# Second attention of a four-block decoder: scores from bf16 three-part stacks instead of f32 head-masked keys

## What was changed

Rotated queries and keys are each split by POOL into three bf16 parts (high, middle, low). The sync engine stores the parts in DRAM and reads them back as stacks of 72 rows a head: 3 turns of 3 parts of 8 dimensions, queries in the order 0,1,2 each turn and keys turned on by one, so one bf16 matmul over 72 rows sums all nine products of parts. A unit's scores are four such matmuls of 128 columns in place of one f32 matmul of 512. The head mask and the masked keys are gone. Score banks are two instead of three, banks for turned probabilities two instead of one. A stack slot holds 16 heads (four units), and there are three slots. Rotary and routing steps are moved to other units.

```diff
-                done(pe, A.kblk_ready, s, t)
-                before = t - 3 if t >= 3 else max(i for i in range(A.n - 3, A.n) if i % 3 == t) - A.n
-                done(pe, A.p_ready, s, before)
-                mm(S_BANKS[t % 3], q_t[:, hf, b * P:(b + 1) * P],
-                   s_kblk[:, t % KB_RING, :, :].rearrange("p h k -> p (h k)")).then_inc(A.s_mm.sem, 1)
+                if t % NB == 0:
+                    turn, slot = divmod((s * A.n + t) // NB, len(l1_slots))
+                    done(pe, stack_in[slot], turn, 127)
+                done(pe, A.p_ready, s, t - 2)
+                for j in range(NB):
+                    q, k = A.stacks(s, t, j)
+                    last = mm(S_PAIR[t % 2][:, j * P:(j + 1) * P], q, k)
+                last.then_inc(A.s_mm.sem, 1)
...
-                done(pe, A.pt_ready, s, u - 1)
+                done(pe, A.pt_ready[u % 2], s, u // 2 - 1)
...
-                    last = nc.tensor.transpose(B6[:, j * P:(j + 1) * P], n_p[:, u % 4, j, :], ident[:])
+                    last = nc.tensor.transpose(T_PAIR[u % 2][:, j * P:(j + 1) * P], n_p[:, u % 4, j, :], ident[:])
...
+    def split_pool(pool, body, j):
+
+        link = Chain(pool, L1.split_chain, body, 6 * j)
+        done(pool, parts_out, 2 * body + j - 1, 255)
...
+        for i in range(2):
+            done(pool, rope_ready, body, 2 * j + i)
+            link(nc.gpsimd.tensor_copy(parts[i][0], x[i]))
+            link(nc.gpsimd.tensor_tensor(out=rest[i], in0=x[i], in1=parts[i][0], op=ALU.subtract))
+            link(nc.gpsimd.tensor_copy(parts[i][1], rest[i]))
+            nc.gpsimd.tensor_tensor(out=parts[i][2], in0=rest[i], in1=parts[i][1], op=ALU.subtract).then_inc(L1.split_ready.sem, 1)
+
+    def rope_pool(pool):
+        def beside(S, t):
+            if S.new and t == 2:
+                split_pool(pool, S.s, 1)
+            if S.ahead and t == 17:
+                split_pool(pool, S.s + 1, 0)
...
+    def stacks_sp(sp):
+        for half in range(2 * NS):
+            body, j = divmod(half, 2)
+            for i in range(2):
+                done(sp, L1.split_ready, body, 2 * j + i)
+                for x in range(2):
+                    for r in range(4):
+                        sp.dma_start(parts_dram[half, i, :, :, 4 * x + r, :, :].rearrange("u a h c -> h u a c"),
+                                     l1_parts[i][64 * x + r:64 * x + 64:4, :, :, :]).then_inc(parts_out.sem, 16)
+            done(sp, parts_out, half, 255)
+            for unit in range(4):
+                slot = (4 * half + unit) % len(l1_slots)
+                if 4 * half + unit >= len(l1_slots):
+                    body, last = divmod((4 * half + unit - len(l1_slots)) * NB + NB - 1, L1.n)
+                    done(sp, L1.s_mm, body, last)
+                part = parts_dram[half, :, unit].rearrange("i a r h c -> i a r (h c)")
+                for i, turn, first, n in STACK_RUNS:
+                    row = 8 * (PARTS * turn + (first if i == 0 else (first - turn) % PARTS))
+                    sp.dma_start(l1_slots[slot][row:row + 8 * n, i, :, :].rearrange("p h c -> p (h c)"),
+                                 part[i, first:first + n].rearrange("a r c -> (a r) c")).then_inc(stack_in[slot].sem, 16)
...
-            if S.ahead and t in (20, 23):
-                if t == 20:
+            if S.ahead and t in (16, 17):
+                if t == 16:
                     done(pe, xnt_ready, S.n, 1)
...
-            if S.ahead and 12 <= t < 12 + ANGLE_STEPS:
+            if S.ahead and 12 <= t < 12 + ANGLE_STEPS // 2:
                 if t == 12:
                     links[:] = [Chain(dve, rope_chain, S.s + 1)]
-                rope_angles_dve(dve, S.s + 1, t - 12, links[0])
-            if S.ahead and t in (21, 24):
-                rope_qk_dve(dve, S.s + 1, 0, (t - 21) // 3, False, links[0])
+                for i in range(2):
+                    rope_angles_dve(dve, S.s + 1, 2 * (t - 12) + i, links[0])
+            if S.ahead and t in (17, 18):
+                rope_qk_dve(dve, S.s + 1, 0, t - 17, links[0])
```

More of the change, by code:

```diff
@@ L867, in __init__ @@
             self.n, self.late = TB * self.groups, O_LAG + 1
-            self.units = TB * KD
-            self.needs_qk, self.needs_v = {}, {}
+            self.needs_v = {}
             self.tail_t = tail_t
@@ L872, in __init__ @@
             self.chain = signal("attn_chain", TB)
-            self.kblk_ready = signal("narrow_kblk_ready", n)
+            self.split_ready = signal("narrow_kblk_ready", 2 * KD)
+            self.split_chain = signal("wide_rk_ready", 3 * 2 * KD)
             self.s_mm = signal("attn_s_mm", n)
             self.negm_ready = signal("attn_negm_ready", n)
+            self.pt_tr = signal("attn_pt_tr", n)
+            self.pt_ready = [signal("attn_pt_ready", n // 2), signal("attn_pn_ready", n // 2)]
             self.p_ready = signal("attn_p_ready", n)
-            self.pt_tr = signal("attn_pt_tr", n)
-            self.pt_ready = signal("attn_pt_ready", n)
             self.o_mm = signal("attn_o_mm", n)
@@ L887, in last_of, with stacks @@
             return u // self.groups if u % self.groups == self.groups - 1 else None
+        def stacks(self, s, u, j):
+            slot = l1_slots[(s * self.n + u) // NB % len(l1_slots)]
+            head = u % NB * NB + j
+            return slot[:, 0, head, :], slot[:, 1, head, :]
     P_LAG = 3
@@ L893, in _build @@
     OUT_AT = O_LAG + 1
-    KB_RING, KB_AHEAD = 4, 3
-    s_kblk = tile(WK, 3072, KB_RING * W).rearrange("p (n h k) -> p n h k", n=KB_RING, h=NB)
+    S_PAIR, T_PAIR = (B4, B5), (B6, B3)
+    PARTS = 3
+    STACK = PARTS * PARTS * 8
     n_on = tile(WK, 5120, 512).rearrange("p (n d) -> p n d", n=2)
@@ L900, in slim_out, with slim_pe @@
         return (B7, Y[1])[blk % 2]
-    def slim_pe(pe, S, q_t, v_flat, o_t, beside):
+    def slim_pe(pe, S, v_flat, o_t, beside):
         A, s = S.A, S.s
@@ L913, in slim_pe @@
             if S.new:
-                c, r, b, hf = place(A, t)
-                done(pe, A.kblk_ready, s, t)
-                before = t - 3 if t >= 3 else max(i for i in range(A.n - 3, A.n) if i % 3 == t) - A.n
-                done(pe, A.p_ready, s, before)
-                mm(S_BANKS[t % 3], q_t[:, hf, b * P:(b + 1) * P],
-                   s_kblk[:, t % KB_RING, :, :].rearrange("p h k -> p (h k)")).then_inc(A.s_mm.sem, 1)
+                if t % NB == 0:
[6 more added lines that the diff above has]
+                last.then_inc(A.s_mm.sem, 1)
             u = t - P_LAG
@@ L929, in slim_pe @@
                 blk, g = u // A.groups, u % A.groups
-                done(pe, A.pt_ready, s, u)
+                done(pe, A.pt_ready[u % 2], s, u // 2)
                 if u in A.needs_v:
@@ L987, in slim_act @@
                 done(act, A.o_mm, s, u - 2)
-                nc.scalar.activation(n_pt[:, u % 2, :], B6, ACT.Copy).then_inc(A.pt_ready.sem, 1)
+                nc.scalar.activation(n_pt[:, u % 2, :], T_PAIR[u % 2], ACT.Copy).then_inc(A.pt_ready[u % 2].sem, 1)
             if S.new:
@@ L993, in slim_act @@
                 for j in range(NB):
-                    last = nc.scalar.activation(n_p[:, i, j, :], S_BANKS[t % 3][:, j * P:(j + 1) * P], ACT.Exp,
+                    last = nc.scalar.activation(n_p[:, i, j, :], S_PAIR[t % 2][:, j * P:(j + 1) * P], ACT.Exp,
                                                 bias=n_negm[:, i, j:j + 1])
@@ L1019, in slim_dve @@
                 done(dve, A.p_ready, s, t - 4)
-                nc.vector.tensor_reduce(n_negm[:, t % 4, 0:NB], S_BANKS[t % 3].rearrange("p (h k) -> p h k", h=NB), AX.X, ALU.max,
+                nc.vector.tensor_reduce(n_negm[:, t % 4, 0:NB], S_PAIR[t % 2].rearrange("p (h k) -> p h k", h=NB), AX.X, ALU.max,
                                         negate=True).then_inc(A.negm_ready.sem, 1)
@@ L1025, in slim_dve @@
                 done(dve, A.o_mm, s, u - 2)
-                nc.vector.tensor_copy(n_pt[:, u % 2, :], B6).then_inc(A.pt_ready.sem, 1)
+                nc.vector.tensor_copy(n_pt[:, u % 2, :], T_PAIR[u % 2]).then_inc(A.pt_ready[u % 2].sem, 1)
             if S.tail and t - A.tail_t in (0, 1):
@@ L1033, in slim_dve, with slim_pool @@
             beside(S, t)
-    def slim_pool(pool, S, k_t, head_sel, beside):
+    def slim_pool(pool, S, beside):
         A, s = S.A, S.s
[L1038 to L1050, removed]
         for t in S.steps:
[L1052 to L1055, removed]
             if S.tail and t - A.tail_t == 2:
@@ L1083, in _build @@
     l1_v = tile(R1, 0, TB * L1H * l1_vw).rearrange("p (t h d) -> p t h d", t=TB, h=L1H)
+    l1_slots = [tile(x, o, 2048)[0:STACK, :].bitcast(BF16).rearrange("p (x h c) -> p x h c", x=2, h=L1H // 2)
+                for x, o in ((WK, 3072), (R2, 1536), (R2, 3584))]
+    l1_parts = [tile(R1, 1280 + 768 * i, 768).bitcast(BF16).rearrange("p (u a c) -> p u a c", a=PARTS, u=4) for i in range(2)]
+    l1_rest = [tile(x, o, 512).rearrange("p (u c) -> p u c", u=4) for x, o in ((R1, 2816), (R2, 5632))]
```

(69 more changed lines are left out.)

## What the kernel has to compute

```
# 32 heads of 8 dimensions; 128 queries and 128 keys in each of the 16 tiles
q = rope((x @ Wq).reshape(b, n, 32, 8), pos)
k = rope(k.reshape(b, ctx_n, 32, 8), pos);  v = v.reshape(b, ctx_n, 32, 8)
logits = einsum('bqhd,bkhd->bhqk', q, k) / sqrt(8)
attn = einsum('bhqk,bkhd->bqhd', softmax(logits), v)
out = attn @ Wout + bout
```

## Baseline

| | |
|---|---|
| median of the timed runs | 2448.9 us |
| profiled execution, its own time | 2458.52 us |
| its span in the profile | 2456.8 us |
| PE busy | 2119.4 us (86%) |
| DVE busy | 1296.4 us (53%) |
| ACT busy | 1101.3 us (45%) |
| POOL busy | 965.7 us (39%) |
| the masked keys on POOL (line 1043), 128 times | 134.5 us busy, 1055 ns each |
| the units of the second attention | from 512 to 897 us |

### Profiler output for the unedited kernel

The page is one execution under the profiler, slowest core; times in us unless marked ns, Lnnn a source line. Parts: engine busy times, 40 slices in busy tenths (PEclk is TensorE's granted clock), DMA queues, the critical chain, the costliest instruction groups (busy, mean ns, idle before and its releaser), DMA issues.

```text
span 2456.8 us, 37250 instructions
## 1 busy us (share of the span) xinstructions
PE 2119.4 (86%) x11277; PEld 1472.5 (60%) x11277; DVE 1296.4 (53%) x3542; ACT 1101.3 (45%) x3317; POOL 965.7 (39%) x879
## 2 busy tenths in 40 slices
PE   6999999879999987978999999988999777884682
PEld 4666666846666664645666656644666456663672
DVE  2545545456667554345555555424333587884233
ACT  4444544335555554335666555432333255551230
POOL 1212211024343443543443545322455511556674
PEclk9999999989999998999999999999999888997896
DMA  9999500200000031660000000044566514324698
GB/s 352 358 351 346 156 1 1 70 1 1 1 19 1 19 89 46 103 153 1 1 1 1 26 12 26 12 143 115 101 103 103 123 29 109 106 85 121 152 182 193
DMA packets 223564, 233.91 MB, mean 95 GB/s; under 512 B 35803, under 2 KB 215267, under 8 KB 222604
## 3 DMA queue, kind: packets, MB, share of 16 engines
q1 hardware_dynamic: 186124, 183.40, 25.1%
q0 software_dynamic: 37248, 48.14, 10.9%
HBM read 95.60 MB, written 143.85 MB: 97 GB/s over the span
## 4 chain that ended last, share of the span: by engine, by line
PE 31%; DVE 7%; issue 6%; DMA 4%; POOL 3%; ACT 2%; SPq 2%; POOLq 0%; DVEq 0%; ACTq 0%
PE ps L135 25%; DMA moe_sum<-xn,work 1%; POOL f_rows L3021 1%; PE ps L584 1%; PE ps L610 1%; PE ps L1897 1%; PE ps L1912 1%; DMA work<-f_rows 1%; POOL moe_sum L3118 1%; DMA moe_sum<-work 1%; PE ps L436 1%; POOL rk L467 0%; ACT work L665 0%; SPq L2991 0%; PE ps L1662 0%
## 5 line engine op out<-in xcount | busy, mean ns | idle before, releaser
L135 PE MATMUL ps<-weights,work 128*128 128x126 f32 (+6 forms) x3188 | 623.4, 331 | 15.8 <-ACT weights L2627 12.0
L135 PEld LDWEIGHTS ps<-weights,work 128*128 128x128 f32 (+2 forms) x3188 | 449.1, 194 | 66.1 <-issue 25.9
L135 PE MATMUL ps<-work,weights 128*128 128x512 f32 (+3 forms) x1408 | 482.6, 467 | 3.2 <-ACT work L674 3.2
L135 PE MATMUL ps<-xn_T,weights 128*128 128x512 f32 (+5 forms) x960 | 364.1, 513 | 19.8 <-DVE qvar L729 8.3
L135 PEld LDWEIGHTS ps<-work,weights 128*128 128x128 f32 (+2 forms) x1408 | 212.9, 185 | 86.4 <-issue 75.3
L1975 POOL DMA_INDIRECT f_sum<-work x120 | 185.4, 1545 | 182.5 <-ACT work L1936 143.9
L749 POOL TENSOR_TENSOR work<-work,rinv 128x512 f32<-128x512 f32 x128 | 133.5, 1043 | 299.2 <-DVE rinv L700 277.0
L135 PEld LDWEIGHTS ps<-xn_T,weights 128*128 128x128 f32 (+3 forms) x960 | 152.0, 192 | 118.4 <-issue 96.8
L1043 POOL TENSOR_TENSOR work<-weights,head_sel 128x512 f32<-128x512 f32 x128 | 134.5, 1055 | 209.4 <-PE ps L135 183.7
L994 ACT ACTIVATE work<-ps,n_negm 128x128 f32<-128x128 f32 x512 | 145.6, 374 | 119.9 <-DVE n_negm L1020 114.3
L3021 POOL DMA_INDIRECT f_rows<-ctx,weights x128 | 125.4, 980 | 148.3 <-DVEq L3110 97.2
(11 more groups left out here) (335 smaller groups left out, 3568.2 us busy)
## 6 DMA issues: line engine op xcount, KB each, us to landing
f_rows<-weights SPq DMA_DIRECT2D x25, 2176.0 KB, 19.6
work<-f_rows SPq DMA_DIRECT2D x120, 136.0 KB, 2.5
weights<-in_L_ffn_gate_up_proj SPq DMA_DIRECT2D x29, 384.0 KB, 4.7
f_rows<-weights SPq DMA_DIRECT2D x4, 2592.0 KB, 25.4
work<-f_rows SPq DMA_DIRECT2D x64, 162.0 KB, 3.5
f_sum<-weights SPq DMA_DIRECT2D x4, 2176.0 KB, 16.4
weights<-in_L_ffn_W SPq DMA_DIRECT2D x96, 88.0 KB
moe_sum<-weights SPq DMA_DIRECT2D x3, 2176.0 KB, 18.1
```

The costliest lines, as they stand in the source:

```text
L135: return nc.tensor.matmul(out, lhsT, rhs, start=start, stop=stop, skip_group_check=True)
```

## A guess before measuring

The prediction took TensorE to bound the second attention: 64 us gained, less 20 of waits on VectorE, less 15 of later start, is 29, so 2449 less 29 gives 2420 us, 8 in 10 between 2375 and 2452.

## Measured

The edit saved 1.4% of the run time.

The changed kernel took 2417.1 us (median of 4 runs, 2413.93 to 2421.77) against 2452.88 us for the kernel before in the same session: ratio 0.9861, 95% interval 0.9839 to 0.9884, so 36 us faster, 1.4%. The profiled execution's span went from 2456.8 to 2419.9 us.

The account below looks back on a forecast made before the run.

Parts of the forecast that it names:

- The scores: Score matmuls of the second attention: four bf16 matmuls at 0.1 us each give TensorE back 64 us over four bodies.
- VectorE's share: Inside the bodies: VectorE's extra work falls in fewer units, so new waits on VectorE, 5 us a body, 20 in all.
- the banks: Score banks of the second attention: only two ahead of VectorE, counted within the 20 us of new waits on VectorE.
- GpSimd's masked keys: Masked keys made by GpSimd: off the path, so their removal brings nothing.
- The start: Before the stage's first scores: split, stores and loads delay it by 4 plus 5 plus 5, some 15 us once.
- Later halves hidden: Stores and loads of later halves: hidden by a lead of more than ten units, over 20 us.

## Looking back

### Why the prediction was right

The prediction said 2420 us and faster; it was 2417.1 us. Its frame held: TensorE gains in every plain unit, VectorE's crowded units keep part of that, the start of the stage comes later, and nothing waits for stacks afterwards. That the sum came within 3 us is partly luck. The gains were put too low, 64 us for the scores that were 81 at most, and nothing for the masked keys that were some 12; the loss inside the stage was put too low as well, 20 us against some 40, by difference; the start was right with 15. The stage and its start then give 81 plus 12 less 40 less 15, 38 us, where 29 was forecast.

The main cause of the outcome: the four scores of a unit hold TensorE 0.22 us where one f32 matmul held it about 0.85, so a plain unit went from 2.19 to 1.56 us. Over 128 units that would be 81 us; the stage gave 53.0 us, its start took 15.3 back, and 37.7 us were left at its end.

**The scores (64 us forecast).** The prediction took 0.1 us for a bf16 matmul of 128 columns, from f32 passes of 126 columns at 0.13 us with their weight load. Issuing the four scores twice moved the next instruction by 0.22 us, 0.055 us each, so the gain of a plain unit was 0.63 us and not 0.5. The Trainium skill, "TensorE: Matmul & The Clock Gate", section "Back-to-back issue gap", has the number of columns over 2.4 plus 2.5 ns for an isolated matmul at the full clock, 56 ns for 128 columns, and about 81 ns sustained with weight loads. The runs here agree with the first figure.

**VectorE's share (20 us forecast as new waits).** The prediction expected new waits because VectorE's extra work falls in fewer units. The new waits came, and part of them for this reason. TensorE's waits in the stage of the kernel before, from 514 to 891 us (what waits, what for, us in total, times, longest):

```profile
PE ps L925 <- DVE work L1026: 15.3, 12, 1.9
PE ps L224 <- DVE xn L253: 8.7, 4, 2.6
PE ps L925 <- ACT work L988: 4.6, 2, 4.0
```

and in that of the changed one, from 529 to 853 us, without its first wait for a stack:

```profile
PE ps L135 <- DVE work L1035: 20.5, 17, 2.8
...
PE ps L224 <- DVE xn L253: 11.0, 4, 3.2
PE ps L135 <- ACT work L1003: 5.8, 5, 3.0
PE ps L135 <- DVE weights L1184: 3.7, 3, 1.2
```

Waiting for VectorE went from 24.0 to 35.2 us, 11 more where 20 was forecast, and all waits from 28.6 to 41.0. With rotation, angles, values and routing put back in their old units, the stage without its border steps took 295.8 us instead of 309.6: the denser schedule cost about 14 us, if the waits at the borders gave the other engines no time to catch up. Spreading only the six angle steps out again gave 1.7, so most of it lies with the other work that was moved; which part of it is not shown. Where work was moved, a stretch of units says little about the scores. In the second body the 8 units from 12 to 19 went from 27.3 to 28.2 us with the change and to 21.6 with the work in its old units, 1 to 2 us of that through the faster norm. The 5 units from 7 to 11, where nothing was moved, went from 16.5 to 13.3, the whole gain of a plain unit each; the 7 from 0 to 6 only from 22.0 to 20.2, 0.26 us each, as VectorE is the one awaited there. Much of this waiting was there before: giving ScalarE VectorE's turn of the copies in the crowded units saved 22.7 us in the stage of the kernel before and 21.8 us in that of the changed one. Of the banks it was right to fear little: with three score banks and one for the turned probabilities the stage took 5.4 us more, not less.

**The clock.** The prediction left it out. After TensorE has waited it runs at the lower of its two levels for some microseconds. Windows of the changed kernel in the crowded stretch (columns: length, busy of PE, PEld, DVE, ACT, POOL, clock, DMA share, GB/s):

```profile
640.60:647.80 7.20, 7.20 (x63) 6.09 (x61) 6.32 (x18) 3.37 (x10) 1.01 (x1) 1.00 0.32 84
647.80:651.00 3.20, 0.04 (x2) 0.02 (x1) 3.13 (x8) 1.33 (x5) 0.00 (x0) 1.00 0.00 0
651.00:658.00 7.00, 6.04 (x34) 5.57 (x35) 6.07 (x12) 3.68 (x12) 0.00 (x0) 0.55 0.31 84
```

PE is busy all through the first window, idle 3.2 us in the second while DVE works 3.13 of them, and in the third the clock is 0.55, near its 1.2 GHz level; there the same eight value products take 2.08 us that took 1.05 before the wait:

```profile
646.77 1.05 PE L135 MATMUL ps<-weights,work 128*128 128x126 f32 x8
650.99 0.66 PE L224 MATMUL ps<-ident,xn 128*128 128x128 f32 x4 [3.16 <-DVE xn L253]
...
653.70 2.08 PE L135 MATMUL ps<-weights,work 128*128 128x126 f32 x8 [0.96 <-DVE work L1035]
```

So a wait costs TensorE twice. With fewer scores to fill the time there is more waiting: the granted clock over the stage fell from 0.97 to 0.92, and it was 0.95 with the scores issued twice and 0.96 with ScalarE's copies. A mean of 0.97 over 374 us is 22 us at the lower level, 0.92 over 321 us is 51; matmuls take twice as long there, so by my estimate the 29 us more cost up to 14 us. With the 12 us more of waits that makes up most of the 28 us by which the stage's 53.0 falls short of 81.

**GpSimd's masked keys (nothing forecast).** This step failed. The prediction said that they were off the path and that their removal would bring nothing. Off the path they were, but they slowed VectorE, which is on it: with them in place its norm took 840 ns and its rotation 649 ns, without them 407 and 519. Putting a product of the same shape back in every unit, unused, made the changed kernel 12.0 us longer in the stage. Four norms beside four such products took 4.68 us instead of 1.38, and TensorE's waits for the norm grew from 11.0 to 19.9 us. The Trainium skill, "SBUF — State Buffer", section "SBUF: two separate sides", says that VectorE and GpSimd share a pair of ports, held by one whole instruction at a time, when VectorE runs in a two-port mode, or reads two inputs from the buffer while GpSimd's instruction reads it too. The slowed instructions fit that, and so does the row maximum from the accumulation banks, unchanged at 688 ns; no run here tells the ports from another cause.

**The start (15 us forecast).** Right: 15.3 us later at the first row maximum, 16.6 at the first scores. The split, the stores and the loads were estimated as 4, 5 and 5 us; the key split took 3.7 us, from its end to the first load it was 7.6 us, since the sixteen stores were issued one after another in 10.7 us, and from there to the scores 5.9 us; 1.9 us had lain between rotation and scores before. Issuing half of them from ScalarE's queue brought the scores some 3 us forward.

**Later halves hidden.** Right: the only wait for a stack in the changed kernel is the first, 15.2 us. It holds because the next keys are rotated at unit 18; with the old places (unit 24) TensorE waited 6.5 us at a border and the stage took 14.3 us longer, 28 us more at the borders less the 14 us that the denser places cost elsewhere.

### What to carry to other kernels

Price a cheaper instruction by the units in which its engine is the one awaited, and read that from the length of the units one by one: here a plain unit took the whole 0.63 us and the seven after a border 0.26 each. Where a change also moves work, put the work back alone before blaming either: here the work in its new units took back about 14 us of what the scores gave. Where two engines share a chore in turns, let the turn follow who is free at that point; this was worth some 20 us in both kernels, more than half of what the large rewrite brought, for three lines. When work leaves an engine that is off the path, ask whom it disturbed while it ran.

### What was not expected of the hardware

A wait of TensorE of about 3 us was followed by several microseconds at the lower clock level (0.55 granted over 7 us, value products 2.08 us instead of 1.05). GpSimd's products made VectorE's norm twice as long (407 to 931 ns on the mean, both with the change) and left its row maximum alone. A bf16 matmul over 72 rows and 128 columns took 0.055 us in a row of eight, weight loads included. Issuing a store of 48 KB in pieces of 256 bytes took the sync engine 0.6 us (median of 128), a load of a stack's rows 0.35 us, so that a queue's issue time is a cost of its own where nothing else can run.
